# Local attention: one full-width product with values for both heads of a pair, instead of two half-width products

**Profile.** One profiled execution on the slowest core, in us unless ns is written; L12 is line 12 of the kernel. 1 busy time (PEld: TensorE's weight loads), 2 busy tenths in 40 slices (PEclk: granted clock), 3 DMA queues, 4 the chain that ended last, 5 costly groups with the idle time before them and its releaser, 6 DMA issues.

```text
span 2207.6 us, 46106 instructions
## 1 busy us (share of the span) xinstructions
PE 2022.2 (92%) x16760; PEld 1068.2 (48%) x16760; DVE 1605.0 (73%) x1878; ACT 1495.3 (68%) x3202; POOL 926.2 (42%) x864
## 2 busy tenths in 40 slices
PE   7899999999999797999999999878999999999997
PEld 3555555555555342343443434325555555555553
DVE  4787888888788377666666666247878878887884
ACT  4777778777877451665666666647877787778774
POOL 2766666666666120000000000027666666666661
PEclk8999999999999995999999999989999999999999
DMA  4111111111101023010101110011111111111111
GB/s 136 27 25 24 24 24 42 30 35 24 28 20 25 21 94 105 23 45 23 45 25 42 33 35 23 1 36 28 25 24 24 24 44 30 35 27 24 24 25 46
DMA packets 56877, 76.92 MB, mean 35 GB/s; under 512 B 9389, under 2 KB 28673, under 8 KB 56741
## 3 DMA queue, kind: packets, MB, share of 16 engines
q1 hardware_dynamic: 56741, 75.10, 12.8%
HBM read 31.50 MB, written 9.10 MB: 18 GB/s over the span
## 4 chain that ended last, share of the span: by engine, by line
PE 47%; DVE 20%; ACT 18%; issue 11%; POOL 1%; DMA 1%; SPq 1%; DVEq 1%; ACTq 0%; POOLq 0%
PE ps L987 7%; PE psr L950 6%; PE ps L971 6%; ACT pr L1482 5%; DVE psum_e L1094 4%; DVE ss L1116 4%; PE psr L831 4%; PE ps L771 4%; PE ps L721 3%; DVE t L1135 2%; ACT gel L1499 2%; PE psr L785 2%; PE psr L821 2%; ACT L1541 2%; PE psr L801 2%
## 5 line engine op out<-in xcount | busy, mean ns | idle before, releaser
L1310 DVE TENSOR_REDUCE nm<-psr 128x1 f32<-128x640 f32 (+6 forms) x352 | 353.0, 1027 | 142.3 <-PE psr L951 140.9
L1655 POOL TENSOR_TENSOR t<-qkn,rope_n 128x512 f32<-128x512 f32 x256 | 360.3, 1429 | 193.0 <-DVE qkn L1125 193.0
L1642 POOL TENSOR_TENSOR pr<-pr,psum_e 128x512 f32<-128x512 f32 x256 | 260.8, 1040 | 229.2 <-DVE psum_e L1103 229.2
L1482 ACT ACTIVATE pr<-ps,nmax 128x128 f32<-128x128 f32 x1024 | 277.5, 386 | 18.4 <-DVE nmax L1153 18.1
L1470 ACT ACTIVATE prT<-psr 128x512 f32<-128x512 f32 x256 | 139.6, 596 | 195.4 <-PE psr L785 195.4
L1578 ACT ACTIVATE y_in<-ps 128x512 f32<-128x512 f32 x308 | 177.5, 597 | 131.9 <-PE ps L974 111.1
L721 PE MATMUL ps<-wqkv_s,hs 128*128 128x512 f32 x512 | 249.8, 611 | 16.9 <-DVE qkn L1125 8.4
L1661 POOL TENSOR_TENSOR t<-t 128x512 f32<-128x512 f32 x128 | 205.4, 1605 | 123.0 <-DVE t L1135 118.1
L1679 POOL COPY gel<-y_att 128x256 f32<-128x256 f32 x16 | 6.3, 401 | 529.1 <-PE ps L987 529.0
L1578 ACT ACTIVATE t<-ps 128x512 f32<-128x512 f32 (+2 forms) x290 | 144.9, 530 | 113.9 <-PE ps L974 79.5
L1153 DVE TENSOR_REDUCE nmax<-ps 128x8 f32<-128x1024 f32 x128 | 156.2, 1221 | 79.7 <-PE ps L771 79.2
(11 more groups left out here) (190 smaller groups left out, 4081.0 us busy)
## 6 DMA issues: line engine op xcount, KB each, us to landing
vprev<-vown SPq DMA_DIRECT2D x260, 128.0 KB, 2.2
prT<-scratch_q SPq DMA_DIRECT2D x24, 144.0 KB
pr<-scratch_k SPq DMA_DIRECT2D x24, 144.0 KB
wqkv_s<-wqkv SPq DMA_DIRECT2D x4, 768.0 KB, 4.5
qkn<-scratch_q SPq DMA_DIRECT2D x20, 144.0 KB
vown<-scratch_k SPq DMA_DIRECT2D x20, 144.0 KB
oT<-scratch_q SPq DMA_DIRECT2D x20, 144.0 KB
qT<-scratch_k SPq DMA_DIRECT2D x20, 144.0 KB
```

Source lines behind the costliest of these rows:

```text
L1310: dve.tensor_reduce(nm[:, g % 2, heads[0]:heads[0] + len(heads), t], where[:, :, 0:(t + 1) * P] if 2 <= t < 4 else flat, axis=AX, op=ALU.m ...
L1482: last = act.activation(pr[:, u, j, :], ps_s[:, j // 4, (j % 4) * P:(j % 4 + 1) * P], ACT.Exp, bias=nmax[:, u, j:j + 1])
L1642: pool.tensor_tensor(half, half, psum_e[:, b % 2, 1, 4 * h:4 * h + 4].unsqueeze(2).broadcast_to([P, 4, P]), ALU.mult).then_inc(p_norm.sem, 1)
L1655: pool.tensor_tensor(dst, src, tab, ALU.mult).then_inc(t2_done.sem, 1)
```

**Starting point.**

| | before |
|---|---|
| time, median of 3 runs | 2214.05 us (2213.69 to 2215.0) |
| the profiled execution: time, span | 2209.51 us, 2207.6 us |
| busy over the span: PE, DVE, ACT, POOL | 92%, 73%, 68%, 42% |
| chain that ended last, by engine | PE 47%, DVE 20%, ACT 18%, issue 11%, others 5% |
| granted TensorE clock, mean | 0.97 |

**Computes.**

```python
def local_attention(q, k, v):
    b, h, n, d = q.shape
    w = n // WINDOW
    bq = q.reshape(b, h, w, WINDOW, d) * QK_SCALE
    bk, bv = (look_around(bk), look_around(bv))      # window before and own window, side by side
    sim = jnp.einsum('bhwid,bhwjd->bhwij', bq, bk)
    sim = jnp.where(mask, -jnp.finfo(sim.dtype).max, sim)
    attn = jax.nn.softmax(sim, axis=-1)
    out = jnp.einsum('bhwij,bhwjd->bhwid', attn, bv)  # the product that the change is about
...
x = x + 0.5 * _L0_ffn_ref(_layernorm(x, axis=-1), ...)
x = x + _L0_attn_ref(_layernorm(x, axis=-1), ...)
x = x + 0.5 * _L0_ffn_ref(_layernorm(x, axis=-1), ...)
```

**Modification.** For each pair and window one matmul takes the place of two: both heads' values (128 columns) are the stationary operand, and both heads' probabilities (2 x 64 columns) the moving one. It gives four 64 x 64 quarters, of which two are useful (head 0's values with head 0's probabilities, head 1's with head 1's). The result of a block takes two banks instead of one, so `JOBS` is laid out anew: 40 places instead of 36, and the two banks of a block must be neighbours. ScalarE copies the useful quarters out in two copies, each of 64 partitions and 512 elements.

```diff
-        JOBS = [("v", 0), ("o2", 0), ("qkt", 0), ("qkt", 1), ("g", 0), ("g", 1), ("pt", 0), ("pt", 1), ("g", 2),
-                ("v", 1), ("o2", 1), ("qkt", 2), ("qkt", 3), ("a", 0), ("a", 1), ("pt", 2), ("pt", 3), ("a", 2),
-                ("v", 2), ("o2", 2), ("qkt", 4), ("qkt", 5), ("w2", 0), ("pt", 4), ("pt", 5), ("wo", 0),
-                ("v", 3), ("o2", 3), ("qkt", 6), ("qkt", 7), ("mean", 0), ("pt", 6), ("pt", 7), ("var", 0), None, None]
+        JOBS = [("v", 0), ("o2", 0), ("o2", 1), ("qkt", 0), ("qkt", 1), ("g", 0), ("g", 1), ("pt", 0), ("pt", 1), ("g", 2), None,
+                ("v", 1), ("o2", 2), ("o2", 3), ("qkt", 2), ("qkt", 3), ("a", 0), ("a", 1), ("pt", 2), ("pt", 3), ("a", 2),
+                ("v", 2), ("o2", 4), ("o2", 5), ("qkt", 4), ("qkt", 5), ("w2", 0), ("pt", 4), ("pt", 5), ("wo", 0), None,
+                ("v", 3), ("o2", 6), ("o2", 7), ("qkt", 6), ("qkt", 7), ("mean", 0), ("pt", 6), ("pt", 7), ("var", 0)]
...
-        SLOT_LAG = {"qkt": (2, 1), "pt": (2, 2), "o2": (1, 3)}
+        SLOT_LAG = {"qkt": (2, 1, 2), "pt": (2, 2, 2), "o2": (2, 3, 1)}
...
+        def pair_bank(s):
+
+            at = JOBS.index(("o2", 2 * s)) % BANKS
+            return psr[:, at:at + 2, :].rearrange("p a (j i q) -> p (a j) i q", j=2, i=2)
...
-                    bank_free(pe, cur, "o2", s)
                     need(pe, pt_sb, *tile, 2 * b + 2)
                     for j in range(PAIRS):
+                        if j % 2 == 0:
+                            bank_free(pe, cur, "o2", 2 * s + j // 2)
                         for w in range(2):
-                            for i in range(2):
-                                last = pe.matmul(bank("o2", s)[i * 64:(i + 1) * 64, j * P + w * 64:j * P + (w + 1) * 64],
-                                                 (vprev, vown)[w][:, b, j * P + i * 64:j * P + (i + 1) * 64],
-                                                 prT[:, b % 2, PAIRS * i + j, w * 64:(w + 1) * 64], start=True, stop=True)
+                            last = pe.matmul(pair_bank(s)[:, j, :, w * 64:(w + 1) * 64],
+                                             (vprev, vown)[w][:, b, j * P:(j + 1) * P],
+                                             prT[:, b % 2, j:2 * PAIRS:PAIRS, w * 64:(w + 1) * 64], start=True, stop=True)
                     last.then_inc(o2_ps.sem, 1)
...
-                    act.activation(oT[:, :, b, :], bank("o2", s).rearrange("p (j q) -> p j q", j=PAIRS),
-                                   ACT.Copy).then_inc(o2_sb.sem, 1)
+                    for i in range(2):
+                        last = act.activation(oT[i * 64:(i + 1) * 64, :, b, :], pair_bank(s)[i * 64:(i + 1) * 64, :, i, :], ACT.Copy)
+                    last.then_inc(o2_sb.sem, 1)
```

More of the change, by code:

```diff
@@ L506, in bank_free @@
                 if kind_j in SLOT_LAG:
-                    per, lag = SLOT_LAG[kind_j]
+                    per, lag, copies = SLOT_LAG[kind_j]
                     slot, half = divmod(number_j, per)
                     tile = back(cur, gone + (slot < lag))
-                    done = per * ((slot - lag) % B) + half + 1
+                    done = copies * ((slot - lag) % B) + min(half + 1, copies)
                 else:
```

**Outcome.** Run time went up by 9.1%.

| | before | after |
|---|---|---|
| time, median | 2213.87 us (2211.0 to 2215.0) | 2413.57 us (2412.18 to 2418.23) |
| ratio, with its 95% interval | | 1.0913 [1.0895, 1.093] |
| span of the profiled execution | 2207.6 us | 2413.0 us |
| mean granted TensorE clock | 0.970 | 0.959 |

The changed kernel is 200 us slower. The likeliest time forecast was 2302 us, and the range ended at 2348 us.

A forecast was written before the change was run, and what follows sets the result against it. The prediction took TensorE, busy for 478.84 of 500 us in the local layers, as the bound. Its terms, +80 - 25 + 40, gave about +95 us, shaded to +88: 2302 us, with 2262 to 2348 in 8 of 10 cases.

The forecast's parts named there:

- the full-width product is no gain for TensorE: Product with values: 16 records of 128 columns take about 1.75 us a block, against 1.09 us for the side-by-side half-width ones.
- 70 to 90 us, less 25 us of slack: TensorE over 128 blocks: 0.55 to 0.7 us more a block, with 0.2 us a block given back to slack.
- each copy of 64 partitions costs about as much as one of 128: ScalarE's output copies: a second at about the first's price, 0.65 us, each still having 512 elements on a partition.
- the second copy and the banks together bring 0.3 us a block, 40 us, to the end: ScalarE's fixed order: keys, inverse norms and banks of the MLP's first matmuls wait behind both copies, adding 40 us.
- VectorE and ScalarE leave TensorE the bound: Local layers: TensorE is busy for 478.84 of 500 us, ScalarE and VectorE well below, so TensorE bounds the change.

**Why the prediction was wrong: the ring of banks cost more than the products.**

The change made the kernel 200 us slower, 2413.57 us against 2213.87 us. The main cause is the new ring of PSUM banks, through which TensorE waits for ScalarE's copies of the outputs: with products and copies as changed but the ring of before, the kernel took 2266.99 us, 56 us more than before, so the ring is worth 144 of the 200 us. (That kernel has no second bank: it writes pairs 2 and 3 over pairs 0 and 1, so its outputs are lost, but TensorE and ScalarE run the same instructions.) The ring alone, with the products and the copy of before, cost 85 us. The longer products cost 10 us when added alone and 44 us when added last, so by either count the ring (85 or 144 us) costs more than they do.

**How the ring does it.** A job waits until the bank of the job four places before has been copied out. Before, the MLP's first matmul of each slot (and the mean) came four places behind the projection of values, copied out long before. With two places for the outputs it comes four places behind the outputs, just produced. In slot 1 it is worst: there ScalarE copies queries and keys before the outputs, and TensorE has the MLP's matmul ahead of the scores. So TensorE stood still there for about 2 us in each tile, 60.4 us over 30 tiles, and the scores stood behind that matmul, though their keys were ready 0.9 us into a wait of 1.93 us. With the scores moved ahead of that one matmul the kernel was 64 us faster, at 2349.54 us. In the other three slots the MLP's gate and output products and the mean wait for 15.5, 17.3 and 19.4 us; with the ring but a single copy and half-width products these three waits were all but gone, so they need the second copy too. In part these waits take the place of old ones: those for the keys fell from 63.5 to 27.7 us in the changed kernel.

**The clock.** Behind eight of the ten 2 us waits between 200 and 700 us the scores ran slow, taking 1.71 to 1.99 us instead of 1.10, as the granted TensorE clock fell. In one tile it was 1.00 while TensorE stood still, 0.50 from 589 to 592 us, and 1.00 again from 593 us, and the scores took 1.99 us there. The changed kernel spent 66 us more at half clock than before, which cost at most 33 us; with the scores moved ahead, 52 of these 66 us went, and the clock stayed at 1.00 from 200 to 700 us. The Trainium skill, "TensorE: Matmul & The Clock Gate", Part 1, says that the clock knows two states, 1.2 and 2.4 GHz, and that the throttled one comes back after idleness; the trace agrees, with 1.00 up to the end of the wait and 0.50 soon behind it.

**Step by step.**

- That the full-width product is no gain for TensorE, since the two half-width ones already ran side by side, was right: 1.78 us a block, forecast as 1.75, against 1.09 us before. The Trainium skill, "TensorEngine Tiling (Array Packing)", Performance Considerations, counts 64 columns of the stationary operand as good for twofold column tiling; the trace agrees in kind: for 1024 moving columns in all, 16 half-width matmuls cost 1.09 us and 8 full-width ones 1.78 us, 1.6 times as much and not twice.
- That this would lengthen the kernel by 70 to 90 us, less 25 us of slack, was wrong. The term was right as work, 0.60 us a block or 77 us, but the products alone made the kernel only 10 us slower. The slack was mis-sized: TensorE filled time in which it had waited, above all for the keys (its busy time in 500 us rose from 478.84 to 492.90 us, its idle time in the whole run fell from 185 to 144 us). The rows of before had 0.46 us of slack a block, 59 us in 128 blocks, of which the prediction gave back 25. Inside the changed kernel the products were worth 44 us (2369.18 us without them), as there is little to hide behind where TensorE waits for copies of what they produce.
- That each copy of 64 partitions costs about as much as one of 128 was right: 594 ns against 649.
- That the second copy and the banks together bring 0.3 us a block, 40 us, to the end was the step that failed. Ring and copies without the longer products cost 156 us, four times as much: 85 us for the ring alone, 32 us for the second copy alone, and the other 39 us where they meet, as both copies must end before the MLP's first matmul may start (in three slots such waits come to 39.5 us with ring and second copy together, and nearly to nothing with either alone). The prediction named this wait, for the MLP's first matmuls, but its 0.3 us a block, 1.2 us in a tile of four blocks, was not worked out from where the copies end in ScalarE's order. In slot 1 alone the wait is 2 us: ScalarE takes square, queries, keys, and only then the outputs, and its two copies end 1.9 us after TensorE has come to the matmul. The waits of the mean and of the next tile's projection of values (14.7 us), and the clock, had no term at all.
- That VectorE and ScalarE leave TensorE the bound was right by the chain (64% TensorE), but being the bound did not keep TensorE from standing still: 269 us in the changed kernel against 185 before, though it had 77 us more work to fill them with.

What stays open: over the whole run TensorE stood still for 269 us in the changed kernel, and for 181 us with the old ring under the same products and copies. These 88 us and the clock's 33 at most leave some 20 us of the ring's 144 without a name. A kernel with the second bank in which the same four jobs wait for nothing was not tried.

**What to carry to other kernels.**

When a job takes two places in a ring of buffers instead of one, write down, for each job, which job now frees its buffer and when that one's copy runs in the copying engine's order; price every pair anew, as the price here was 144 us of 200 and the extra matmul time alone 10. Extra work on the busiest engine is free as far as it fills that engine's own waits (of 77 us of longer products 10 stayed), so read these waits first. An engine that must wait for one job should have a ready one ahead of it: one moved call gave back 64 us. The Trainium skill, "Perfetto Trace Analysis", Optimizing Tensor Performance, Matmuls, recommends rotating independent groups of matmuls through banks so that one's copy overlaps the next one's matmuls; the trace here shows where that ends: with two of four banks for one job, the MLP's matmul came back to a bank of the outputs while it was still being copied.

**What the runs showed of the hardware.**

That the clock would fall inside the local layers had not been expected. Before, it was 1.00 from 200 to 700 us; after, 0.97. In the tile shown it stood at 1.00 through a wait of 1.93 us of TensorE and at 0.50 in the scores behind it, which took 1.99 us instead of 1.10. Without that wait, with the scores moved ahead of it, the clock stayed at 1.00 in the same stretch.
